# Layers 3 and 4 of a four-layer convolution kernel: halo copies shared out anew between SyncE and GpSimd, border fix on ScalarE

**Profiler page.** How to read it: one execution, slowest core, us unless ns; L and a number is a source line. 1 busy time by engine, 2 the same in 40 slices (tenths; PEclk the granted TensorE clock), 3 DMA queues, 4 the chain that set the end, 5 groups by cost and what they waited for, 6 DMA issues and landing times.

```text
span 542.2 us, 9596 instructions; the slowest of 8 cores (532.7 to 542.2 us)
## 1 busy us (share of the span) xinstructions
PE 415.3 (77%) x3562; PEld 251.5 (46%) x3562; DVE 340.4 (63%) x898; ACT 238.2 (44%) x444; POOL 255.1 (47%) x418
## 2 busy tenths in 40 slices
PE   0000288999999879998727799999997999588927
PEld 0000144666666446555414456666653666355613
DVE  0545469767775307999999798888867744232301
ACT  0668632665566524787687124444440322121201
POOL 9500032556660007666669676655547165322120
PEclk9999989999999889999977899999999999898968
DMA  8999840444536597999001444444444677766624
GB/s 227 326 335 339 292 158 13 107 130 124 127 103 98 94 101 71 86 79 82 4 0 16 78 82 81 81 83 89 79 81 82 163 259 250 227 179 201 219 104 174
DMA packets 46436, 73.47 MB, mean 136 GB/s; under 512 B 34355, under 2 KB 36278, under 8 KB 42550
## 3 DMA queue, kind: packets, MB, share of 16 engines
q1 hardware_dynamic: 36352, 48.00, 43.9%
q10 hardware_dynamic: 2742, 17.99, 8.6%
q0 software_dynamic: 7296, 6.88, 4.2%
HBM read 33.60 MB, written 23.99 MB: 106 GB/s over the span
## 4 chain that ended last, share of the span: by engine, by line
PE 56%; DVE 22%; SPq 9%; DMA 7%; issue 5%; ACT 1%; DVEq 0%
PE acc L1060 33%; PE acc L1071 17%; DVE dense_stats L932 7%; DMA y<-x 6%; SPq L451 6%; DVE arena L957 6%; DVE y L962 3%; SPq L425 2%; PE acc L1154 2%; DVE turned L742 1%; PE acc L1007 1%; DVE acc L749 1%; DVE arena L760 1%; DVE agg L941 1%; PE acc L1159 1%
## 5 line engine op out<-in xcount | busy, mean ns | idle before, releaser
L1060 PE MATMUL acc<-y,arena 64*128 64x384 f32 x1152 | 218.0, 492 | 2.5 <-DVE arena L760 2.3
L607 ACT ACTIVATE y<-acc 128x768 f32<-128x768 f32 x99 | 79.9, 807 | 176.8 <-PE acc L1071 176.8
L1060 PEld LDWEIGHTS acc<-y,arena 64*128 64x128 f32 x1152 | 117.9, 190 | 73.3 <-ACT y L607 4.9
L1071 PE MATMUL acc<-arena 64*128 64x384 f32 x576 | 120.9, 495 | 23.6 <-issue 19.9
L525 POOL TENSOR_SCALAR arena<-arena,cst,fill 128x24 f32<-128x24 f32 (+1 forms) x192 | 77.7, 424 | 96.8 <-issue 87.3
L1007 PE MATMUL acc<-cst 128*128 128x384 f32 x96 | 41.3, 581 | 78.6 <-DMA y<-x 64.1
L1071 PEld LDWEIGHTS acc<-arena 64*128 64x128 f32 x576 | 57.7, 190 | 63.0 <-issue 23.3
L548 POOL TENSOR_TENSOR y<-arena,y 128x1536 f32<-128x1536 f16 x18 | 65.0, 3640 | 40.2 <-DVE arena L957 40.2
L376 POOL DMA_DIRECT2D arena<-y x128 | 65.8, 522 | 27.5 <-PE acc L1071 25.4
L1007 PEld LDWEIGHTS acc<-cst 128*128 128x128 f32 x96 | 21.7, 233 | 93.4 <-issue 72.1
L1154 PE MATMUL acc<-arena,wd_side 128*32 128x384 fp8e4 (+2 forms) x1536 | 55.2, 294 | 10.6 <-ACT arena L667 5.2
(11 more groups left out here) (82 smaller groups left out, 289.7 us busy)
## 6 DMA issues: line engine op xcount, KB each, us to landing
y<-x SPq DMA_DIRECT2D x15, 1152.0 KB, 36.8
out<-y ACTq DMA_DIRECT2D x15, 1152.0 KB, 7.7
arena<-y SPq DMA_DIRECT2D x128, 70.5 KB
signs<-arena POOLq DMA_DIRECT2D x8, 625.0 KB, 4.6
arena<-signs SPq DMA_DIRECT2D x20, 250.0 KB, 7.5
arena<-y SPq DMA_DIRECT2D x64, 71.9 KB
arena<-x SPq DMA_DIRECT2D x64, 70.5 KB
arena<-x SPq DMA_DIRECT2D x32, 71.9 KB
```

The lines of the kernel that those rows point to most:

```text
L607: nc.scalar.activation(y[:, 2 * g:2 * g + 2, k * KN:(k + 1) * KN], acc[:, 2 * k:2 * k + 2, 0:KN], ACT.Identity, accum_out=sums[:, g, k:k + ...
L1060: nc.tensor.matmul(acc[:, 2 * k + odd, 0:KN], w_center[at, slot, 2 * q + odd, :], y[at, 2 * g + odd, k * KN:(k + 1) * KN], start=step == 0 ...
L1071: nc.tensor.matmul(acc[:, 2 * k + odd, 0:KN], w_halo[at, slot, q, :], halo[slot_of(bt)][at, q, k * KN:(k + 1) * KN], start=False, stop=Tru ...
```

**Starting point.**

- time, median of 3 runs: 543.84 us (539.62 to 543.89)
- the profiled execution: 544.02 us, span 542.2 us on core 4; cores 532.7 to 542.2 us
- busy in the span: PE 77%, DVE 63%, POOL 47%, ACT 44%
- stretch 310 to 405 us (layer 3): PE busy 93.21 of 95 us, PEclk 1.00, DMA share 0.44
- stretch 420 to 467 us (layer 4): PE busy 46.71 of 47 us, PEclk 1.00, DMA share 0.72
- stretch 467 to 473 us: PE busy 0.44 of 6 us, PEclk 0.67
- stretch 515 to 526 us: PE busy 0.27 of 11 us, PEclk 0.74
- issued in layers 3 and 4, KB each: arena<-y from SyncE 70.5 and 71.9, from GpSimd 8.8; out<-y 1152.0

**Computes.**

```python
x = x + dynamic_depthwise(_gn(x), L0...)   # layer 1: 3x3 depthwise, taps from pooled = mean(_gn(x)) through w1, relu, w2
x = x + dense_sign_conv(_gn(x), L1_W)      # layer 2: 3x3, 32 -> 32 channels, signs of x and W
x = x + dynamic_depthwise(_gn(x), L2...)   # layer 3, as layer 1
x = x + dynamic_depthwise(_gn(x), L3...)   # layer 4, as layer 1
# _gn: mean and variance over pairs of channels and all of H, W
```

**Change tried.** In layers 3 and 4 SyncE issues the left and right copies alone (4 per batch) and GpSimd the top, bottom and corner copies (16 per batch); in the first batch of layer 3 SyncE also issues the top copies (8 and 12). ScalarE does the border fix with an activation in place of GpSimd's `tensor_scalar`, in its own order between evictions, two batches ahead. The stores of layer 4, which ScalarE issued, are issued by SyncE among the side copies. Layers 1 and 2 compute and copy as before.

```diff
+        CROSS, FLANKS = SIDES[:4], SIDES[4:]
...
+        def sp_kinds(bt):
+
+            return SIDES if bt < BATCHES else CROSS[:2] + FLANKS if bt == BATCHES else FLANKS
+
+        def pool_kinds(bt):
+            return CORNER if bt < BATCHES else CROSS[2:] + CORNER if bt == BATCHES else CROSS + CORNER
...
+        def wait_copies(eng, bt):
+            eng.wait_ge(fill_ready, bt // BATCHES + 1)
+            eng.wait_ge(halo_sides[slot_of(bt)], copies_landed(sp_kinds, bt))
+            eng.wait_ge(halo_corners[slot_of(bt)], copies_landed(pool_kinds, bt))
...
-                copy_halo(sp, SIDES, bt, halo_sides)
+                copy_halo(sp, sp_kinds(bt), bt, halo_sides)
...
-            for bt in range(BATCHES, ND * BATCHES):
+            def store(g):
+                wait_evicted(sp, 2 * PAIRS + g + 1)
+                at = slice(2 * g, 2 * g + 2)
+                sp.dma_start(out[:, at].rearrange("p c g w -> p (c g w)"),
+                             y[:, at, :].rearrange("p c n -> p (c n)")).then_inc(stored[g], 16)
+
+            late = (ND - 1) * BATCHES + LATE_SLOTS
+            for bt in range(BATCHES, late):
                 sides(bt)
+
+            store(0)
+            for bt in range(late, ND * BATCHES):
+                sides(bt)
+                for g in range(BATCH_PAIRS):
+                    store((bt - late) * BATCH_PAIRS + g + 1)
+            for g in range((BATCHES - LATE_SLOTS) * BATCH_PAIRS + 1, PAIRS - 1):
+                store(g)
...
-                copy_halo(pool, CORNER, bt, halo_corners)
+                copy_halo(pool, pool_kinds(bt), bt, halo_corners)
...
+            for bt in range(BATCHES, ND * BATCHES):
+                corners(bt)
...
+            def late_border(bt):
+
+
+
+                d, b = bt // BATCHES, bt % BATCHES
+                wait_copies(act, bt)
+                for kinds in ((0, 1), (2, 3)):
+                    for q in range(BATCH_PAIRS):
+                        strips = border_strips(bt, q)
+                        for kind in kinds:
+                            pair = b * BATCH_PAIRS + q
+                            fix = nc.scalar.activation(
+                                strips[kind], strips[kind], ACT.Identity, scale=cst[:, C_INSIDE + kind:C_INSIDE + kind + 1],
+                                bias=fill[:, d % 2, kind, pair:pair + 1])
+                    if kinds[0] == 0:
+                        link(fix)
+                fix.then_inc(late_border_done, 1)
+
+            def late_evictions(d):
+                late_border(d * BATCHES)
+                for g in range(PAIRS):
+                    evict(d, g)
+                    if g == 0:
+                        late_border(d * BATCHES + 1)
+                    elif g % BATCH_PAIRS == 1 and g // BATCH_PAIRS + 2 < BATCHES:
+                        late_border(d * BATCHES + g // BATCH_PAIRS + 2)
...
-                if g < PAIRS - 1:
-
-                    wait_evicted(act, 2 * PAIRS + g + 1)
-                    at = slice(2 * g, 2 * g + 2)
-                    act.dma_start(out[:, at].rearrange("p c g w -> p (c g w)"),
-                                  y[:, at, :].rearrange("p c n -> p (c n)")).then_inc(stored[g], 16)
+            late_evictions(2)
```

More of the change, by code:

```diff
@@ L58 @@
 TOP, BOTTOM, LEFT, RIGHT, CORNERS, ONES_ROW = 0, 16, 32, 40, 48, 52
-SP_COPIES = 12
-POOL_COPIES = 8
 SUBS = 32
@@ L330, in conv_preact_kernel @@
         border_done = sem("border_done")
+        late_border_done = sem("late_border_done")
         ring_ready = sem("ring_ready")
@@ L365, in users, with copies_landed, border_strips @@
             return [t for t in range(bt) if slot_of(t) == slot_of(bt)]
+        def sp_kinds(bt):
+            return SIDES if bt < BATCHES else CROSS[:2] + FLANKS if bt == BATCHES else FLANKS
+        def pool_kinds(bt):
+            return CORNER if bt < BATCHES else CROSS[2:] + CORNER if bt == BATCHES else CROSS + CORNER
+        def copies_landed(kinds, bt):
+            return 16 * sum(2 * len(kinds(t)) for t in users(bt) + [bt])
+        def border_strips(bt, q):
+            of = halo[slot_of(bt)][:, q]
+            by_patch = of.rearrange("p (g w) -> p g w", w=WS)
+            return of[:, 0:WS], of[:, N - WS:N], by_patch[:, :, 0], by_patch[:, :, WS - 1]
+        def wait_copies(eng, bt):
+            eng.wait_ge(fill_ready, bt // BATCHES + 1)
+            eng.wait_ge(halo_sides[slot_of(bt)], copies_landed(sp_kinds, bt))
+            eng.wait_ge(halo_corners[slot_of(bt)], copies_landed(pool_kinds, bt))
         def copy_halo(eng, kinds, bt, done):
@@ L505, in corners @@
                 wait_halo_source(pool, bt)
-                copy_halo(pool, CORNER, bt, halo_corners)
+                copy_halo(pool, pool_kinds(bt), bt, halo_corners)
             def border(bt):
                 nonlocal links
[L513 to L517, removed]
+                wait_copies(pool, bt)
                 for kinds in ((0, 1), (2, 3)):
                     for q in range(BATCH_PAIRS):
-                        of = halo[slot][:, q]
-                        by_patch = of.rearrange("p (g w) -> p g w", w=WS)
-                        strips = (of[:, 0:WS], of[:, N - WS:N], by_patch[:, :, 0], by_patch[:, :, WS - 1])
+                        strips = border_strips(bt, q)
                         for kind in kinds:
-                            pair = b * BATCH_PAIRS + q
+                            pair = bt * BATCH_PAIRS + q
                             fix = nc.gpsimd.tensor_scalar(
                                 strips[kind], strips[kind], cst[:, C_INSIDE + kind:C_INSIDE + kind + 1],
-                                fill[:, d % 2, kind, pair:pair + 1], ALU.mult, ALU.add)
+                                fill[:, 0, kind, pair:pair + 1], ALU.mult, ALU.add)
                     if kinds[0] == 0:
@@ L538, in _ @@
             nc.gpsimd.memset(arena[:, A_STAGE // 4:A_TAPS // 4], 0.0).then_inc(stage_clean, 1)
[L539 to L571, removed]
@@ new lines, in _ @@
+            border(0)
+            border(1)
+            for b in range(BATCHES):
+                if b > 0:
+                    pool.wait_ge(sign_ready, b * BATCH_PAIRS)
+                    write_signs(pool, b - 1, slice(0, STAGED // 2), sign_out[(b - 1) % 2])
+                if b + HALO_SLOTS < BATCHES:
+                    corners(b + HALO_SLOTS)
+                if b + 2 < BATCHES:
+                    border(b + 2)
+            pool.wait_ge(sign_ready, PAIRS)
+            write_signs(pool, BATCHES - 1, slice(0, STAGED // 2), sign_out_last)
@@ L574, in _ @@
+            for w in range(WINDOWS):
+                for second, half in ((0, 0), (0, 1), (1, 1)):
+                    n = w * D_HALVES + second
+                    pool.wait_ge(d_turned, n + 1)
+                    to, add = dense_chunk(n, half)
+                    nc.gpsimd.tensor_tensor(to, add, to, ALU.add).then_inc(pool_added, 1)
+            for bt in range(BATCHES, ND * BATCHES):
+                corners(bt)
         @block.scalar
@@ L708, in _ @@
             root(1)
-            for g in range(PAIRS):
-                evict(1, g)
+            late_evictions(1)
             root(2)
-            for g in range(PAIRS):
-                evict(2, g)
-                if g < PAIRS - 1:
-                    wait_evicted(act, 2 * PAIRS + g + 1)
-                    at = slice(2 * g, 2 * g + 2)
-                    act.dma_start(out[:, at].rearrange("p c g w -> p (c g w)"),
-                                  y[:, at, :].rearrange("p c n -> p (c n)")).then_inc(stored[g], 16)
+            late_evictions(2)
         @block.vector
@@ L1101, in depthwise @@
                     pe.wait_ge(halo_w_ready, n + 1)
-                    pe.wait_ge(border_done, d * BATCHES + g // BATCH_PAIRS + 1)
+                    if d == 0:
+                        pe.wait_ge(border_done, g // BATCH_PAIRS + 1)
+                    else:
+                        pe.wait_ge(late_border_done, (d - 1) * BATCHES + g // BATCH_PAIRS + 1)
                     edges(d, g, 0)
```

**After the run.** Run time went down by 3.2%.

The changed kernel takes 525.22 us (median of 4 runs, 523.07 to 526.41) against 542.62 us before (539.62 to 543.89): ratio 0.9679, 95% interval 0.9645 to 0.9712, so 17.4 us less. The profiled executions took 523.07 us (span 521.2) and 544.02 us (span 542.2). They lie 21.0 us apart, as the one before was its kernel's slowest run and the one after its kernel's fastest.

A forecast was written before the change was run, and what follows sets the result against it. The prediction took SyncE's issue of halo copies to bound the pace, with layer 4 using up its lead. Layer 4's 26 us gain gave 518 us, plus 3 us for slowed copies and ScalarE's waits: 521 us, range 514 to 534 us.

The forecast's parts named there:

- What bounds the kernel: Layer 4: TensorE's waits are halo copies landing late behind SyncE's issue; 118.2 us against layer 3's 91.7 us.
- SyncE's pace: Layers 3 and 4: SyncE issues at 1.17 us per copy, 14 us per batch, against TensorE's 11.5; layer 4 uses up the lead.
- GpSimd's issue: Layers 3 and 4: sixteen copies at 0.52 to 0.59 us each, about 9 us per batch, within TensorE's 11.5 us.
- way to slower: Eight-partition copies cost GpSimd SyncE's 1.17 us: 19 us per batch, about 600 us in all; slower by over 1% had 0.08.
- The 557 us given for 0.94 us: Whole kernel: about 557 us if a copy of eight partitions costs GpSimd 0.94 us.
- The border fix on ScalarE: Eight strips per batch at about 0.23 us, 1.9 us, should hide in 2.6 us between full third and bank reuse.
- the whole reserve: 3 us left for copies slowed by the stores and for ScalarE's in-order waits, raising 518 us to 521 us.
- The stores on SyncE: SyncE is left four copies and two stores per batch; the move of the stores got no size.
- The sum: Layer 4 falls from 118.2 towards 92 us, 26 us less, giving 518 us; with 3 us left aside, 521 us.

**Why the prediction was right, and where one step of it missed.**

The main cause is outright this: in layer 4 of the kernel before, SyncE needed 17.8 us to issue a batch's twelve halo copies while the stores ran, TensorE needed 11.5 us per batch, and it waited for the last of the copies. The change leaves SyncE four of the twelve, and GpSimd issues the rest at about 0.56 us each. Layer 4 fell from 118.2 to 94.1 us, and to 93.7 us when the border fix was put back on GpSimd and only copies and stores stayed moved. Moving the copies with all else equal (border fix and stores on ScalarE in both) took the kernel from 554.29 to 530.25 us, 24.0 us. That figure holds for a kernel whose ScalarE waits for late copies ahead of its evictions: 9.8 us of it were stalls in layer 3, which the kernel before did not have.

- **What bounds the kernel.** The prediction took layer 4's excess over layer 3 (118.2 against 91.7 us) for halo copies that land late behind SyncE's issue. That held. SyncE's last issue ended at 516.72 us, the border fix that needs the copy began at 522.40 us, and TensorE's longest wait ended with it, at 525.73 us. With the copies moved, the waits of 5.60, 3.48 and 10.79 us went.
- **SyncE's pace.** The prediction took one mean, 1.17 us per copy and 14 us per batch, for both layers, and said that layer 4 uses up the lead. The conclusion held, but the mean hid two prices: 1.00 us per copy in layer 3 and 1.49 us in layer 4, beside the stores (medians 0.82 and 1.49 us). Twelve copies take 12.0 us in layer 3, a little over the 11.5 us that TensorE needs for a batch, and the 21 us by which SyncE starts ahead of TensorE cover that (its first copy of layer 3 stands at 293.57 us; 299.67 us, from which the prediction counts, is only where the window began); at 17.8 us in layer 4 the lead is lost. With the stores of fifteen of the sixteen pairs left out and no copy moved, the price in layer 4 was 0.93 us, 11.2 us for twelve, and the kernel before took 521.11 us and did not stall. Why an issue takes longer beside stores (a full queue, or engines shared with large packets) was not separated. The Trainium skill, "DMA: Bandwidth & Descriptors", section "Issuing engines are not separate DMA queues", says that DMAs of all issuing engines run on the same 16 DMA engines, and that issuing from several saves only the sequencer's time for it, usually small relative to the DMA itself. The traces agree: an issue on GpSimd of about 0.56 us stands beside a median of 5.6 us from issue to landing, and layer 4's DMA share rose from 0.62 to 0.71 while it became 24 us shorter, so it was issue time that was saved. But the many issues of a batch stand one behind another, and it was their sum that TensorE waited for.
- **GpSimd's issue.** The prediction gave 0.52 to 0.59 us per copy and 9 us per batch. Measured were 0.543 us in the mean, 518 to 598 ns from 311 us on, and 8.6 us per batch. Its way to slower, that eight partitions would cost GpSimd 0.94 to 1.17 us each, did not come about. Had they, a batch would have taken 15 us or more. The 557 us given for 0.94 us do not follow from the sum that gave 600 us for 1.17 us: fifteen batches of 15.0 us from 300 us and the same 19 us behind them are about 545 us.
- **The border fix on ScalarE: the step that missed.** The prediction priced a strip at 0.23 us, from a 128x32 activation, so 1.9 us per batch, and said that this should just hide in the 2.6 us between a full third and the reuse of its bank. A strip's record is 0.394 us (24 elements) or 0.495 us (48), and eight of them, overlapping, take 3.0 us. This doesn't hide. The timeline of ScalarE after the change shows an eviction, the border fix and the evictions behind it with no gap, and the chain of waits shows TensorE beside it:

```profile
320.61 0.81 ACT L628 ACTIVATE y<-acc 128x768 f32<-128x768 f32 x1 [1.12 <-PE acc L1111]
321.32 3.01 ACT L727 ACTIVATE arena<-arena,fill,cst 128x24 f32<-128x24 f32 x8
324.24 1.48 ACT L628 ACTIVATE y<-acc 128x768 f32<-128x768 f32 x2
326.77 0.81 ACT L628 ACTIVATE y<-acc 128x768 f32<-128x768 f32 x1 [1.05 <-PE acc L1111]
```

```profile
321.83 0.65 PE acc L1111 x4
...
325.05 0.11 issue
325.17 0.92 PE acc L1100 x4
```

  The slack of 2.6 us was read rightly: the third is full at 322.48 us and TensorE wants its bank at 325.05 us. But its eviction, which would take 0.81 us, starts at 324.24 us only, behind the border fix. TensorE then waits 0.11 us, and its next four matmuls take 0.92 us in place of the 0.65 us that four take elsewhere in the chain.

  From one pair's last eviction to the next pair's the time is 326.77 - 320.61 = 6.16 us, and 5.80 us for pairs without a border fix between them. Seven such places per layer give 7 x 0.36 = 2.5 us, which is layer 3's growth from 91.66 to 94.14 us, and what layer 4 has over 91.66 us as well: 5.0 us in both. The prediction had set 3 us aside for this and for copies slowed by the stores. The latter cost nothing visible, and the former took the whole reserve and more.
- **Is the border fix's move needed, then?** By itself it made the kernel slower (554.29 us against 542.68 us in the same rounds), since ScalarE's evictions waited behind late copies. But put back on GpSimd, with the rest of the change in place, the kernel took 534.12 us against the change's 525.22 us. There GpSimd issues 44 copies before its first border fix of layer 3, which so begins 9.0 us later; after that sixteen issues and the fix fill GpSimd with 11.9 us per batch, and layer 4 takes 93.7 us against 94.1. So nearly all of the loss comes from the order at the start of layer 3, and whether a better order on GpSimd would do without ScalarE's help was not tried. As built, the fix on ScalarE costs 5.0 us and saves that late start.
- **The stores on SyncE.** The prediction gave this no size. With the stores back on ScalarE the kernel took 530.25 us; layer 4 took 99.0 us in place of 94.1. Store issues of 0.34 us in ScalarE's order add to the delay of the border fix, 12.64 us per batch against 11.96 (470.92 - 458.96 between border fixes after). The intervals of the two ratios overlap (0.9645 to 0.9712 and 0.9698 to 0.9825), so this part rests on the traces more than on the times.
- **The sum.** Predicted were 26 us from layer 4, less 3, and 521 us; measured were 24.1 us from layer 4, less 2.5 in layer 3, so 21.6 us; layer 3 began 0.9 us later and the gap between the layers was 0.3 us shorter, which gives the 21.0 us between the profiled executions. Between the medians it is 17.4 us. The profiled execution before was the slowest of its kernel, and its stalls differ by core: core 2 of it had waits of 1.44, 6.93 and 3.24 us and a span of 532.7 us, where core 4 had 542.2 us. A sum taken from the slowest core of the slowest run promised a few us too much; that it lay only 4 us from the measured time is in part owed to the 3 us set aside without a price of their own.

**What to carry to other kernels.**

Price DMA issue by engine and by stretch, not by one mean over the kernel: twelve copies cost SyncE 12.0 us in a quiet layer and 17.8 us beside stores, and against TensorE's 11.5 us only the second was more than the lead could cover. Take the mean for such a sum: the median of layer 3, 0.82 us, would have promised 9.8 us for twelve. When an engine in order gets small operations between evictions, compare the time from the start of one eviction to the deadline of the next with the sum of all that stands between; ScalarE was 48% busy in layer 4 and still delayed TensorE at each of the seven border fixes between its evictions. Work that waits for a transfer should not stand ahead of evictions unless the transfer is surely early: the same move made the kernel 11.6 us slower with late copies and cost 5.0 us with early ones.

**What the runs showed of the hardware that was not expected.**

GpSimd's issue of a halo copy from SBUF, 518 to 598 ns for one partition and for eight, beside stores and without, was shorter than SyncE's, 616 ns at best. In layer 1, where the same shapes are copied from DRAM, SyncE's issue took 299 ns in the median and 272 ns at best (93 copies), and from SBUF in layer 3 818 and 616 ns. Layer 1's copies come in bursts with waits between them and layer 3's without a pause, so the source is not shown to be the only reason. An in-place Identity activation on 24 elements with a scale and a bias per partition took 394 ns, where a Sqrt on 32 elements without them took 229 ns; whether the function, the operands or the in-place strips cost it was not tried.

The two levels of TensorE's clock show in equal groups. Four matmuls of `edges` took 1.65 us on the chain right behind the stall of 10.79 us, in which the clock had fallen: in the stretch from 525.70 to 527.40 us the granted clock was 0.50, the level of 1.2 GHz. At the start of layer 4, where it was 1.00, the level of 2.4 GHz, they took 0.92 us.
